# Dense experts: token blocks outside and experts inside, with the down weights stationary and the result of a block kept in one PSUM bank

### Which function is being tuned?

```python
D, F, E, K = 128, 176, 16, 2

def _mlp(h, wg, wu, wd):
    return silu(h @ wg) * (h @ wu) @ wd

probs = softmax(x_tokens @ router_w + router_b)
vals, idx = top_k(probs, K)
vals = vals / (sum(vals) + 1e-9)
...
within = (pos < C)
...
gathered = expert_outputs[idx_flat, pos_c] * (vals_flat * within)[:, None]
output_tokens = gathered.reshape(N, K, d).sum(axis=1)
return x + _mlp(x, sw_gate, sw_up, sw_down) + output_tokens.reshape(b, s, d)
```

### What does the change do?

The loops are turned: a block of 512 tokens is outside and the 17 experts are inside, the shared one first. The weights of all 17 experts are loaded at the start of the stage and kept. The down weights are now stationary, and 512 tokens of hidden activations move: two matmuls a unit, which accumulate over all 17 experts of a block in one bank. The result then has channels on the partitions. The routing weight has to be in the hidden activations by then, along the tokens and the same on each partition: for each routed unit a matmul of a 48-row selector (sel) with the transposed weights (w_t) puts it on 128 partitions. The weights are for this split into three bf16 parts each, so that three products of 1 and a part give the f32 value, and turned by 16 transposes ahead of the second unit. VectorE multiplies the SiLU results by the spread weight before the product with the up part. At the end of a block ScalarE copies the bank, four f32 transposes turn it back, into the bank of the spread weight, and VectorE adds it to x in one operation. The hardware loops are unrolled. The sum of x and the normed tokens comes behind the first unit's products instead of ahead of them.

In the diff "..." stands for the removed lines, which are in the listing above.

```diff
@@ -673,140 +673,185 @@
 def experts0(nc, c, sem, ap, x, hn, hn_t, weight, ps):
...
+    N, PARTS = E0 + 1, 3 * E0
+    loaded = [sem(f"e_loaded{n}") for n in range(N)]
+    step, split, sel_ready = sem("e_step"), sem("e_split"), sem("e_sel")
+    w_turned, w_taken = sem("e_wturned"), sem("e_wtaken")
+    up_ready, silu_done, h_ready, down_ready = sem("e_up"), sem("e_silu"), sem("e_h"), sem("e_down")
+    spread, scaled = sem("e_spread"), sem("e_scaled")
+    out_taken, out_turned, added, prev = sem("e_outtaken"), sem("e_outturned"), sem("e_added"), sem("e_init")
     with ExitStack() as ctx:
         def sb(name, shape, dt=F32):
             return ctx.enter_context(nc.sbuf_tensor(name, shape, dt))
...
+        wgu, wd0, wd1 = sb("e_gu", [P, N, F0W]), sb("e_da", [P, N, D]), sb("e_db", [F0R, N, D])
+        part, rest, parts = sb("e_part", [P, NT, E0], BF16), sb("e_rest", [P, NT, E0]), sb("e_parts", [P, NT, PARTS])
+        w_t, sel = sb("e_wt", [PARTS, T], BF16), sb("e_sel", [PARTS, E0, P], BF16)
+        pick = sb("e_pick", [PARTS, E0])
         s0 = [sb(f"e_s0{b}", [P, BLK]) for b in range(2)]
         s1 = [sb(f"e_s1{b}", [F0R, BLK]) for b in range(2)]
         h0 = [sb(f"e_h0{b}", [P, BLK]) for b in range(2)]
         h1 = [sb(f"e_h1{b}", [F0R, BLK]) for b in range(2)]
+        out_t = sb("e_out", [P, BLK])
+        spread_bank, out_bank = ps[:, 6], ps[:, 7]
         block = ctx.enter_context(nc.Block())
+        def expert(n):
+            return E0 if n == 0 else n - 1
         @block.sync
         def _(sp):
...
+            for n in range(N):
+                e = expert(n)
+                sp.dma_start(wgu[:, n], ap["w_gu"][e]).then_inc(loaded[n], 16)
+                sp.dma_start(wd0[:, n], ap["w_d0"][e]).then_inc(loaded[n], 16)
+                sp.dma_start(wd1[:, n], ap["w_d1"][e]).then_inc(loaded[n], 16)
         @block.tensor
         def _(pe):
...
+            def up(k):
+                b, n = k // N, k % N
+                if b == 0:
+                    pe.wait_ge(loaded[n], 48)
+                if k >= 2:
+                    pe.wait_ge(h_ready, k - 1)
+                o, r = ps[:, 3 * (k % 2):3 * (k % 2) + 3], hn_t[:, b * BLK:(b + 1) * BLK]
+                pe.matmul(o[:, 0], wgu[:, n, 0:P], r, start=True, stop=True)
+                pe.matmul(o[0:64 + F0R, 2], wgu[:, n, 2 * P:F0W], r, start=True, stop=True)
+                pe.matmul(o[:, 1], wgu[:, n, P:2 * P], r, start=True, stop=True).then_inc(up_ready, 1)
+            def spread_weight(k):
+                b, n = k // N, k % N
+                if n == 0:
+                    return
+                if n > 1:
+                    pe.wait_ge(scaled, 2 * (E0 * b + n - 1))
+                elif b:
+                    pe.wait_ge(added, b)
+                pe.matmul(spread_bank, sel[:, n - 1], w_t[:, b * BLK:(b + 1) * BLK], start=True, stop=True
+                          ).then_inc(spread, 1)
+            def down(k):
+                b, n = k // N, k % N
                 pe.wait_ge(h_ready, k + 1)
...
+                if n == 0 and b:
+                    pe.wait_ge(out_taken, b)
+                pe.matmul(out_bank, wd0[:, n], h0[k % 2][:], start=(n == 0), stop=False, skip_group_check=True)
+                pe.matmul(out_bank, wd1[:, n], h1[k % 2][:], start=False, stop=(n == N - 1), skip_group_check=True
+                          ).then_inc(down_ready, 1)
+            def turn_out(b):
+                pe.wait_ge(out_taken, b + 1)
+                pe.wait_ge(scaled, 2 * E0 * (b + 1))
+                for j in range(TPB):
+                    last = pe.transpose(spread_bank[:, j * P:(j + 1) * P], out_t[:, j * P:(j + 1) * P], c["ident"][:])
+                last.then_inc(out_turned, 1)
+            up(0)
+            pe.wait_ge(split, 1)
+            for r in range(2):
+                if r:
+                    pe.wait_ge(w_taken, 2)
+                for i in range(8):
+                    last = pe.transpose(ps[0:PARTS, 6 + i // 4, (i % 4) * P:(i % 4 + 1) * P], parts[:, 8 * r + i],
+                                        c["ident"][:])
+                    if i % 4 == 3:
+                        last.then_inc(w_turned, 1)
+            pe.wait_ge(w_taken, 4)
+            pe.wait_ge(sel_ready, 1)
+            for k in range(NB * N):
+                if k + 1 < NB * N:
+                    up(k + 1)
+                if k % N == 0 and k:
+                    turn_out(k // N - 1)
+                    down(k)
+                    spread_weight(k + 1)
+                else:
+                    if k + 1 < NB * N:
+                        spread_weight(k + 1)
+                    down(k)
+            turn_out(NB - 1)
         @block.scalar
         def _(act):
...
+            def silu(k):
                 act.wait_ge(up_ready, k + 1)
...
+                if k >= 2:
                     act.wait_ge(h_ready, k - 1)
...
+                o = ps[:, 3 * (k % 2):3 * (k % 2) + 3]
+                act.activation(s0[k % 2][:], o[:, 0], ACT.Silu)
+                act.activation(s1[k % 2][:], o[0:F0R, 2], ACT.Silu).then_inc(silu_done, 1)
+            silu(0)
+            for q in range(4):
+                act.wait_ge(w_turned, q + 1)
+                act.copy(w_t[:, q * BLK:(q + 1) * BLK], ps[0:PARTS, 6 + q % 2]).then_inc(w_taken, 1)
+            for k in range(1, NB * N):
+                silu(k)
+                if k % N == 0:
+                    act.wait_ge(down_ready, k)
+                    if k > N:
+                        act.wait_ge(out_turned, k // N - 1)
+                    act.copy(out_t[:], out_bank).then_inc(out_taken, 1)
+            act.wait_ge(down_ready, NB * N)
+            act.wait_ge(out_turned, NB - 1)
+            act.copy(out_t[:], out_bank).then_inc(out_taken, 1)
         @block.vector
         def _(dve):
+            steps = [0]
+            def then(ins):
+                steps[0] += 1
+                ins.then_inc(step, 1)
+                dve.wait_ge(step, steps[0])
+            def hidden(k):
+                b, n = k // N, k % N
+                dve.wait_ge(silu_done, k + 1)
+                o = ps[:, 3 * (k % 2):3 * (k % 2) + 3]
+                if n:
+                    m = E0 * b + n - 1
+                    dve.wait_ge(spread, m + 1)
+                    dve.tensor_tensor(s1[k % 2][:], spread_bank[0:F0R], s1[k % 2][:], ALU.mult).then_inc(scaled, 1)
+                    dve.tensor_tensor(s0[k % 2][:], spread_bank, s0[k % 2][:], ALU.mult).then_inc(scaled, 1)
+                    dve.wait_ge(scaled, 2 * m + 1)
+                if k >= 2:
+                    dve.wait_ge(down_ready, k - 1)
+                dve.tensor_tensor(h1[k % 2][:], o[64:64 + F0R, 2], s1[k % 2][:], ALU.mult)
+                if n:
+                    dve.wait_ge(scaled, 2 * m + 2)
+                dve.tensor_tensor(h0[k % 2][:], o[:, 1], s0[k % 2][:], ALU.mult).then_inc(h_ready, 1)
+            def add(b):
+                dve.wait_ge(out_turned, b + 1)
+                xb = x[:, TPB * b:TPB * b + TPB].rearrange("p i d -> p (i d)")
+                dve.tensor_tensor(xb, spread_bank, xb, ALU.add).then_inc(added, 1)
+            w = weight[:, :, 0:E0]
+            then(dve.tensor_copy(part[:], w))
+            dve.tensor_copy(parts[:, :, 0:E0], part[:])
+            then(dve.tensor_tensor(rest[:], w, part[:], ALU.subtract))
+            then(dve.tensor_copy(part[:], rest[:]))
+            dve.tensor_copy(parts[:, :, E0:2 * E0], part[:])
+            then(dve.tensor_tensor(rest[:], rest[:], part[:], ALU.subtract))
+            then(dve.tensor_copy(part[:], rest[:]))
+            dve.tensor_copy(parts[:, :, 2 * E0:PARTS], part[:]).then_inc(split, 1)
+            then(dve.tensor_tensor(pick[:], c["ident"][0:PARTS, 0:E0], c["ident"][0:PARTS, E0:2 * E0], ALU.add))
+            then(dve.tensor_tensor(pick[:], pick[:], c["ident"][0:PARTS, 2 * E0:PARTS], ALU.add))
+            dve.tensor_copy(sel[:], pick[:].unsqueeze(2).to_broadcast([PARTS, E0, P])).then_inc(sel_ready, 1)
+            hidden(0)
             dve.tensor_tensor(x[:], x[:], hn[:], ALU.add).then_inc(prev, 1)
...
+            for k in range(1, NB * N):
+                hidden(k)
+                if k % N == 0:
+                    if k == N:
+                        dve.wait_ge(prev, 1)
+                    add(k // N - 1)
+            add(NB - 1)
 def attention_inputs(nc, c, sem, ap, y_t, v_all, nt0, sd0, parts, ps):
```

More of the change, by code:

```diff
@@ L674, in experts0 @@
 def experts0(nc, c, sem, ap, x, hn, hn_t, weight, ps):
-    loaded = [sem("e_loaded0"), sem("e_loaded1")]
-    up_ready, silu_done, h_ready = sem("e_up"), sem("e_silu"), sem("e_h")
-    down_ready, added, prev = sem("e_down"), sem("e_added"), sem("e_init")
+    N, PARTS = E0 + 1, 3 * E0
[5 more added lines that the diff above has]
+    out_taken, out_turned, added, prev = sem("e_outtaken"), sem("e_outturned"), sem("e_added"), sem("e_init")
     with ExitStack() as ctx:
@@ L681, in sb @@
             return ctx.enter_context(nc.sbuf_tensor(name, shape, dt))
```

(19 more changed lines are left out.)

### What does the profiler show before the change?

One profiled execution on the slowest core, in us unless ns is written; L12 is line 12 of the kernel. 1 busy time (PEld: TensorE's weight loads), 2 busy tenths in 40 slices (PEclk: granted clock), 3 DMA queues, 4 the chain that ended last, 5 costly groups with the idle time before them and its releaser, 6 DMA issues. The chain is left out here.

```text
span 3967.2 us, 60083 instructions
## 1 busy us (share of the span) xinstructions
PE 3195.9 (81%) x16418; PEld 1408.7 (36%) x16418; DVE 2813.3 (71%) x7091; ACT 2414.7 (61%) x3503; POOL 1178.1 (30%) x3736
## 2 busy tenths in 40 slices
PE   5899799994577777777777777603999999999879
PEld 3577555553122222222222222101333333333354
DVE  3356444445699999999999999887666666666526
ACT  2256311111799999999999999702555555555420
POOL 0011000003477777777777777500000000000000
PEclk7679899996799999999999999856999999999979
DMA  0000000001540000000000000000000000000000
GB/s 19 6 1 0 7 12 11 11 9 47 69 111 0 1 0 0 0 0 0 0 0 0 0 0 0 1 0 23 19 10 18 9 18 18 9 18 9 5 25 11
DMA packets 24339, 49.62 MB, mean 13 GB/s; under 512 B 6144, under 2 KB 13872, under 8 KB 24080
## 3 DMA queue, kind: packets, MB, share of 16 engines
q1 hardware_dynamic: 24208, 48.24, 5.2%
HBM read 34.20 MB, written 14.02 MB: 12 GB/s over the span
## 5 line engine op out<-in xcount | busy, mean ns | idle before, releaser
L1636 DVE SCALAR_TENSOR_TENSOR b_em<-banks,b_e 128x512 f32<-128x512 f32 x1024 | 651.2, 685 | 333.2 <-ACT b_e L1576 193.9
L1133 DVE MAX8 f_cand<-banks 128x8 f32<-128x256 f32 x2048 | 762.2, 420 | 91.8 <-PE banks L1016 89.0
L1576 ACT ACTIVATE b_e<-banks 128x512 f32<-128x512 f32 x1024 | 536.9, 606 | 452.9 <-PE banks L1490 452.9
L1125 DVE TENSOR_SCALAR_CACHE_REDUCE f_s<-banks 128x2048 f32<-128x2048 f32 x256 | 582.2, 2274 | 35.7 <-PE banks L1016 35.7
L1016 PE MATMUL banks<-f_k,f_q 128*128 (+1 forms) x2048 | 558.5, 420 | 58.3 <-DMA f_k<-parts_k 48.8
L1033 PE MATMUL banks<-f_ones,f_reject 128*128 128x512 bf16 x1024 | 380.4, 387 | 208.1 <-DVE f_cand L1133 200.1
L1074 ACT ACTIVATE f_unused<-f_s,nt 128x2048 bf16<-128x2048 f32 x256 | 508.9, 1988 | 51.8 <-DVE f_s L1125 50.5
L1088 ACT ACTIVATE f_s<-f_s,nt 128x2048 bf16<-128x2048 f32 x256 | 508.8, 1987 | 3.8 <-POOL nt L1267 3.6
L1082 ACT ACTIVATE f_unused<-f_s,f_b1s 128x2048 bf16<-128x2048 f32 x256 | 508.8, 1988 | 3.2 <-POOL f_b1s L1249 3.2
L1514 PE MATMUL banks<-b_em,b_v 128*32 128x512 f32 x2048 | 490.6, 598 | 0.0
L1513 PE MATMUL banks<-b_e,b_v 128*32 128x512 f32 x2048 | 490.6, 598 | 0.0
(11 more groups left out here) (338 smaller groups left out, 4925.3 us busy)
## 6 DMA issues: line engine op xcount, KB each, us to landing
f_q<-parts_q SPq DMA_DIRECT2D x36, 128.0 KB
f_k<-parts_k SPq DMA_DIRECT2D x36, 128.0 KB
stacks_q<-f_q SPq DMA_DIRECT2D x4, 1152.0 KB
stacks_k<-f_k SPq DMA_DIRECT2D x4, 1152.0 KB
b_km<-stacks_k SPq DMA_DIRECT2D x16, 288.0 KB
b_q<-stacks_q SPq DMA_DIRECT2D x16, 288.0 KB
b_kt<-stacks_k SPq DMA_DIRECT2D x16, 288.0 KB
e_gu<-in_w_gu SPq DMA_DIRECT2D x17, 184.0 KB, 2.3
```

The costliest lines, as they stand in the source:

```text
L1125: dve.tensor_scalar(s[t % RING][:], ps[:, 0:NB].rearrange("p a k -> p (a k)"), 1.0, None, ALU.mult, ALU.max, accum_out=mx_all[:, t:t + 1]) ...
L1133: dve.max(cand[t % 2][:, 8 * n:8 * n + 8], ps[:, NB + n // 2, (n % 2) * PART:(n % 2 + 1) * PART]).then_inc(near_read, 1)
L1576: act.activation(e[j % KEPT][:], ps[:, M_BANK[j % BATCH]], ACT.Exp).then_inc(exp_done, 1)
L1636: dve.scalar_tensor_tensor(out=em[j % KEPT][:], in0=ps[:, T_BANK[j % BATCH]], scalar=0.0, in1=e[j % KEPT][:], op0=ALU.is_ge, op1=ALU.mult) ...
```

### How long did it take before?

| what | before |
|---|---|
| median time (lowest to highest of 3) | 3979.61 us (3965.8 to 3998.22) |
| profiled execution: its time / its span | 3968.96 us / 3967.2 us |
| mean granted TensorE clock, share of full | 0.899 |
| busy in the span: TensorE, its weight loads | 3195.9 us, 1408.7 us |
| busy in the span: VectorE, ScalarE, GpSimd | 2813.3, 2414.7, 1178.1 us |
| first down matmul of the stage starts at, last one | 488.8 us, 895.4 us |
| from 600 to 700 us: TensorE, VectorE, ScalarE busy | 100.00, 42.69, 17.12 us |
| granted clock from 600 to 700 us | 0.98 |

### What was expected?

TensorE was taken to bound the expert stage; some 90 us removed and some 20 given back were put as a net gain of about 75 us, to 3902 us, 8 times in 10 between 3872 and 3932.

### Did it help?

The kernel now needs 1.2% less time.

| what | before | after |
|---|---|---|
| median time (lowest to highest) | 3974.84 us (3965.8 to 3998.22), 4 runs | 3930.82 us (3919.98 to 3932.88), 4 runs |
| ratio of the times, 95% interval | | 0.9875 (0.9827 to 0.9922) |
| span of the profiled execution | 3967.2 us | 3931.0 us |
| first weight transfer issued to first statistics of the next norm (the expert stage) | 477.27 to 898.35: 421.1 us | 491.66 to 859.39: 367.7 us |
| span before that stage, span behind it | 477.3 us, 3068.9 us | 491.7 us, 3071.6 us |

The kernel became faster by 44 us in the medians; by the ratio of the runs its time is 1.25% less.

A forecast was written before the change was run, and what follows sets the result against it.

The forecast's parts named there:

- some 90 us less matmul time: Expert stage, TensorE: 64 routed units save 1.3 us each and 4 shared ones 1.6, some 90 us in all.
- some 20 us given back: Around the units: weight transposes and copies 10 to 12 us, result transposes 7, longer tail and late sum 2 to 3.
- TensorE bounds the stage, before and after: Expert stage: TensorE runs without a gap, 5.91 us a unit before; after, about 4.6 routed and 4.3 shared.
- The products on VectorE and the path between two units stay hidden: Between units: 3.9 to 4.1 us after the last up matmul, under 4.6 or so of TensorE work; products 2.8 a unit.
- the way to a slower kernel, 8.6 us a unit: A spread released after the preceding scaling breaks two units' overlap: 2.7 us more a unit, about 4163 us; slower, chance 0.04.
- Two down matmuls of 512 columns cost 1.71 us: Each expert unit: two wide matmuls take 1.71 us, replacing eight down matmuls of 128 columns that take 3.3 us.
- The spread, put at 0.3 us: Each routed unit: one added bf16 matmul of 512 columns, at most 0.40 us by a later stage's row, estimated at 0.3.
- not 10 to 12: Before the second unit: 16 transposes of the weights and their copies, estimated to give back 10 to 12 us.
- a modelled duration of 0.45 us: Results: 16 transposes at 0.45 us each, 7 us given back.
- Other stages unchanged: Outside the expert stage: TensorE's time should not move.

### Why the prediction came out as it did

The forecast was 3902 us (3872 to 3932): a net gain of 75 us, from some 90 us less matmul time and some 20 us given back. (These terms add up to 70 us and 3910 us; 3902 is 78 below the 3979.6 us of before.) Measured were 3930.8 us, 44 us less in the medians and 53.4 us less in the expert stage itself. The direction held, and the range by 1.2 us, which was luck: the units gave about 47 us and not 90, some 4 us were given back outside them and not 20 in all, 10 us came from falls of the clock that the forecast did not name, and the code ahead of the stage, taken for fixed, moved by 14 us in the profiled executions.

The main cause of the gain: the down product has a part of 128 rows and one of 48, and where consecutive matmuls differ in that number, the weight load of the second does not run under the first. Before the change eight such alternations made a unit's down matmuls 3.23 us. With zero rows put up to 128, and nothing else changed in the kernel before, they took 1.78 us, the expert stage 307.2 us instead of 421.1 and the whole kernel 3858.1 us instead of 3992.2. Together with the first up matmul's load, also covered then, the unit fell from 5.91 to 4.36 us: 1.55 us a unit, 0.19 for each of the eight changes of row count, was uncovered loading. The change leaves four such places in a routed unit: with both 48-row operands, the second down matmul's and the spread's, filled up to 128 rows, the changed kernel's unit went from 5.20 to 4.51 us, 0.69 us or 0.17 a place, and its time to 3877.0 us. The change's 0.71 us a unit is then 0.86 us less uncovered loading (1.55 to 0.69), less 0.15 us by which its matmuls take longer once every load is covered (4.51 against 4.36 us): two wide down matmuls cost 1.71 us where eight narrow ones cost 1.78, and the spread comes on top with 0.22. So making the down matmuls fewer and wider, which the forecast paid for, was worth 0.07 us a unit by itself.

Point by point:

- **TensorE bounds the stage, before and after**: right. From 520 to 780 us it was busy for 260.00 of 260.00 us after the change, with VectorE at 131.83 (from the windows of both engines). The Trainium skill, Trainium Kernel Development and Optimization, Performance Expectations, calls matmul busy time a bad measure of how close a kernel is to its roofline, as matmuls are pipelined; the trace agrees: it was 260.00 us in the unchanged kernel too, where a quarter of a unit was uncovered loads.
- **The products on VectorE and the path between two units stay hidden**: right. The forecast left half a microsecond (its terms for TensorE add up to 4.9 us, not 4.6). The second of the last products ended at 608.34 us and the down matmul that needs it started at 609.94, 1.6 us later. The double buffering held, so the way to a slower kernel, 8.6 us a unit, did not come about.
- **Two down matmuls of 512 columns cost 1.71 us**: this is the step that failed. It took the 0.85 us from up matmuls, which follow matmuls of the same 128 rows. Behind a change of rows the pair cost 2.11 us; with equal rows it cost exactly 1.71. The spread, put at 0.3 us, cost 0.32 plus 0.09 of the load ahead of it, and the first up matmul another 0.10. So the unit came to 5.20 us, not 4.6. The trace of before already held this: its down loads start with their own matmul (600.67 and 600.67 us), its up loads 0.43 us ahead of theirs.
- **Given back, 20 us**: too much. From the first transfer to the first down matmul the stage took 14.66 us instead of 11.58, 3.1 more and not 10 to 12, as the split ran while the first weights were on their way and the first eight transposes were taken over 1.2 us after their start (499.18 to 500.36). A clock that rose sooner hid another 1.2 us: the first unit's three up matmuls took 4.1 us at a granted clock of 0.65 of full, and 5.3 us at 0.50 before the change. Four transposes of a block's result took 0.44 us (593.79 to 594.23), not 1.8, as a modelled duration of 0.45 us was taken for a distance of starts. From the last unit's first gate matmul to the norm it took 14.10 us instead of 11.95, 2.2 more. This error ran against the first one and hid a part of it.
- **The sum of the stage**: 57.4 us less in the 65 units from the third to the last, 1.9 more ahead of them and 2.2 more behind them make the 53.4. Of the 57.4 about 47 are the units' own length: 59 of them became 0.71 us shorter, three without a spread 1.23, and three with the transposes of a result 0.57. The other 10 were in no term of the forecast: before the change six of the 65 units took 7.6 us and not 5.91, each with a stretch in which the granted clock had fallen from 1.00 to 0.50 of full. After the change no unit has such a stretch, and neither has any in the kernel before with its 48-row operand filled up, where all 65 took 4.36 or 4.37 us.
- **Other stages unchanged**: right for the work, but their time moved by 14.4 us ahead of the stage in the profiled executions, which the forecast held for fixed.

On loads the Trainium skill, TensorE: Matmul & The Clock Gate, Step-by-step: what each phase is for, says that TensorE pulls a weight load ahead of running matmuls if their row groups don't conflict or if it goes to the background weight buffer. The trace agrees for equal row counts (0.43 us ahead) and shows that 48 rows behind 128, or 128 behind 48, are not pulled ahead; no run here shows which condition of the page that meets.

### What carries over to other kernels?

Look at where a weight load starts against its matmul before counting matmuls and columns: if both start together, the load is uncovered, and a change of row count between neighbours is a thing to look for. Filling the short operand up with zero rows removed it here, the filled matmul taking the 0.85 us of its neighbours, and brought the kernel before more than the rearrangement did: 113.9 us of the stage against 53.4. An end of a matmul that is modelled must not be summed; sum distances of starts.

### What did the hardware show that was not expected?

- A change of row count between f32 matmuls costs 0.19 to 0.20 us at either number of columns: 1.55 us for eight with 128 columns, and 0.39 us for two with 512, as the changed kernel's unit fell from 5.20 to 4.81 us with the down operand alone filled up. The two changes around the bf16 spread cost 0.30 together (4.81 to 4.51 us with the spread filled up too). Only 48 against 128 rows was tried. The 48 rows by themselves don't forbid the overlap: in the first unit of a block the spread (48 rows) follows the second down matmul (48 rows), and its load starts 0.42 us ahead of it. In the timeline after:

```profile
595.18 1.12 PE L743 MATMUL banks<-e_h,e_db 48*128 48x512 f32 x2
595.72 0.09 PEld L734 LDWEIGHTS banks<-e_wt,e_sel 48*128 48x128 bf16 x1 [0.24 <-issue]
596.14 0.38 PE L734 MATMUL banks<-e_wt,e_sel 48*128 48x512 bf16 x1
```

- TensorE's clock can fall while the profile shows it busy without a gap. Before the change, the granted clock fell from 1.00 (2.4 GHz) to 0.50 (1.2 GHz) six times between the third unit and the last, each time within 0.5 us after the eight narrow down matmuls of a unit, and a unit with such a fall took 1.7 us longer. Two stretches of the kernel before, ahead of one fall and in it, with busy time and number of instructions of TensorE, its loads, VectorE, ScalarE and GpSimd, the granted clock, the share and the rate of the transfers:

```profile
622.00:625.00 3.00, 3.00 (x16) 2.04 (x14) 1.36 (x2) 1.07 (x2) 0.00 (x0) 1.00 0.00 0
626.00:629.00 3.00, 3.00 (x5) 1.16 (x4) 0.99 (x4) 0.00 (x0) 0.00 (x0) 0.50 0.00 0
```

With the rows filled up the same kernel had none (granted clock 1.00 from 506 to 790 us, 0.97 from 492 to 886 us without). Why it fell in these six units and not in the others stays open.

- The code ahead of the stage, the same in all kernels, took one of two times in the profiled executions: 477.3 (before), 477.5 and 477.7 us (both operands, and the down operand, filled up), or 491.7 (after), 492.6 (before, filled up) and 491.9 us (without the spread). It follows neither the old nor the new form of the stage. The granted clock differs from 20 to 40 us already (0.83 before, 1.00 after), and the course of the work from 40 to 60 us; first before, then after, in the same columns:

```profile
40.00:60.00 20.00, 16.09 (x78) 9.89 (x76) 10.26 (x11) 7.63 (x12) 0.00 (x0) 0.98 0.00 1
```

```profile
40.00:60.00 20.00, 20.00 (x60) 13.80 (x59) 3.96 (x6) 3.33 (x6) 0.00 (x0) 1.00 0.00 1
```

The one with the higher granted clock there had fewer matmul records (60 against 78). What decides between the two was not tried and stays open; with 14 us it is a third of the measured gain, so the stage's own length is the better measure of this change.
